# Order of input transfers, layer-norm statistics and state readouts in a fused sequence-mixing and FFN layer

### Which function is being tuned?

```python
def attn(x, proj_in_w, proj_in_b, proj_out_w, proj_out_b, A, B_w, C_w, D_param):
    x_proj = x @ proj_in_w.T + proj_in_b                  # 2048 x 2048
    delta = softplus(x_proj @ B_w.T)                      # 16 states
    sigA = sigmoid(A)
    def step(h, inp):
        x_t, d_t = inp
        h = h * sigA + x_t[:, :, None] * d_t[:, None, :]
        return h, h.sum(axis=1) @ C_w.T + D_param * x_t
    y = scan(step, 0, over time)
    return y @ proj_out_w.T + proj_out_b + x

def ffn(x, w_gate, w_up, w_down, s_gate, s_up, s_down):   # int8, 2048 x 8192
    gate = silu((x @ w_gate) * s_gate)
    return ((gate * ((x @ w_up) * s_up)) @ w_down) * s_down

x = x + layernorm(attn(layernorm(x), ...))
x = x + layernorm(ffn(layernorm(x), ...))                 # out
```

### What was edited?

SyncE queues all twelve x transfers without waiting for weights; GpSimd's first eight weight loads are released by the arrival of parts of x. ScalarE makes the first 8 casts of window 1 and all 16 of window 2. TensorE's statistics of windows 1 and 2 move ahead of projections that wait for weights. The 32 state readouts leave the shared sequence: they write banks 4 to 7, two in turn for each half, and each is issued between the matmuls of a tap group or an output projection.

```diff
+COPIED = (0, 8, 16)
 def inproj_groups():
-    early = [(0, 0), (1, 0), (2, 0), (3, 0)]
-    early += [(t, 1) for t in range(4)]
-    early += [(t, w) for t in (4, 5, 6) for w in (0, 1)]
+    early = [(t, w) for w in (0, 1) for t in range(3)]
+    early += [(t, w) for t in (3, 4, 5) for w in (0, 1)]
     early += [(t, 2) for t in range(4)]
...
 def read_groups():
...
-    for i in range(2, NG):
-        g += [("tap", 2, i)] + [("y", 0, t) for t in range(4 * i - 8, 4 * i - 4)]
-    g += [("out", 0, 0)]
-    for t in range(1, 5):
-        g += [("out", 0, t)] + [("y", 1, s) for s in range(4 * t - 4, 4 * t)]
-    g += [("out", 0, t) for t in range(5, 12)]
+    g += [("tap", 2, i) for i in range(2, NG)]
+    g += [("out", 0, t) for t in range(12)]
...
+Y_IN_TAP = {1: {9: 0, 14: 1}}
+Y_IN_TAP.update({g: {4: 3 * g - 4, 9: 3 * g - 3, 14: 3 * g - 2} for g in range(2, NG)})
+Y_IN_OUT = {0: {2: 14, 5: 15}}
+Y_IN_OUT.update({t: {4 * i + 2: 4 * t - 4 + i for i in range(4)} for t in range(1, 5)})
...
     def sync_program(e):
         for w, (m0, m1) in enumerate(MAINW):
-            if w == 1:
-                ring_wait(e, 0)
-            if w == 2:
-                ring_wait(e, 2)
             for q in range(4):
...
     def gpsimd_program(e):
         e.wait_ge(x_in[0][2], 16)
-        for n in range(3):
+        ring_load(0)
+        e.wait_ge(x_in[1][0], 16)
+        ring_load(1)
+        e.wait_ge(x_in[1][2], 16)
+        ring_load(2)
+        e.wait_ge(x_in[2][1], 16)
+        for n in range(3, R):
             ring_load(n)
-        e.wait_ge(x_in[1][2], 16)
-        for n in range(3, 7):
-            ring_load(n)
-        e.wait_ge(x_in[2][2], 16)
-        ring_load(7)
...
     # ScalarE, ln1_squares(w)
                 e.activation(out=XPj(j, m0 + PAD, a1), in_=Xj(j, m0, m1),
                              func=AF.Square).then_inc(l1_sq, 1)
+                if j < COPIED[w]:
+                    e.copy(out=XNj(j, m0 + PAD, a1), in_=Xj(j, m0, m1)).then_inc(l1_copy, 1)
...
     # VectorE, ln1_casts(w)
-            for j in range(DT):
+            for j in range(COPIED[w], DT):
...
     # VectorE, taps of window 2 and what follows
-        tap(2, 1)
-        for g in range(2, NG):
+        for g in range(1, NG):
+            for t in Y_IN_TAP[g].values():
+                y_state(0, t)
             tap(2, g)
-            for t in range(4 * g - 8, 4 * g - 4):
-                y_state(0, t)
-        out_evict(0, 0)
-        for t in range(1, 5):
-            out_evict(0, t)
-            for s in range(4 * t - 4, 4 * t):
-                y_state(1, s)
+        for n in range(5):
+            for t in Y_IN_OUT[n].values():
+                y_state(1 if n else 0, t)
+            out_evict(0, n)
...
     # TensorE
         ln1_stats(0)
         in_proj_j([0], 0)
+        ln1_stats(1)
         in_proj_t(1, [0])
         in_proj_t(2, [0])
-        ln1_stats(1)
-        in_proj_t(3, [0])
-        in_proj_j([0, 1, 2, 3], 1)
+        in_proj_j([0, 1, 2], 1)
+        ln1_stats(2)
+        in_proj_t(3, [0, 1])
         in_proj_t(4, [0, 1])
         in_proj_t(5, [0, 1])
-        ln1_stats(2)
-        in_proj_t(6, [0, 1])
         in_proj_j([0, 1, 2, 3], 2)
         for t in range(4, DT):
-            in_proj_t(t, [2] if t < 7 else [0, 1, 2])
+            in_proj_t(t, [2] if t < 6 else [0, 1, 2])
...
     # TensorE, tap(k, g); out_proj likewise with Y_IN_OUT
+                if k == 2 and g > 0 and j in Y_IN_TAP[g]:
+                    y_state(0, Y_IN_TAP[g][j])
...
-        def y_state(w, ts):
-            e.wait_ge(ss_act, w + 1)
-            for t in ts:
-                p = rg_bank(RG[("y", w, t)])
-                e.matmul(p[:, 0:512], RT(N_CW)[0:16, t * 128:(t + 1) * 128], SST[w],
-                         start=True, stop=True).then_inc(grp_mm, 1)
+        def y_state(w, t):
+            if t < 2:
+                e.wait_ge(ss_act, w + 1)
+                e.wait_ge(dr_vec, 4)
+            else:
+                e.wait_ge(y_out, 16 * w + t - 1)
+            e.matmul(pb[4 + 2 * w + t % 2][:, 0:512], RT(N_CW)[0:16, t * 128:(t + 1) * 128], SST[w],
+                     start=True, stop=True).then_inc(y_mm, 1)
```

More of the change, by code:

```diff
@@ L46, in inproj_groups @@
 def inproj_groups():
-    early = [(0, 0), (1, 0), (2, 0), (3, 0)]
-    early += [(t, 1) for t in range(4)]
-    early += [(t, w) for t in (4, 5, 6) for w in (0, 1)]
+    early = [(t, w) for w in (0, 1) for t in range(3)]
+    early += [(t, w) for t in (3, 4, 5) for w in (0, 1)]
     early += [(t, 2) for t in range(4)]
-    late = [(t, w) for t in range(4, DT) for w in ((2,) if t < 7 else (0, 1, 2))]
+    late = [(t, w) for t in range(4, DT) for w in ((2,) if t < 6 else (0, 1, 2))]
     return early, late
@@ L330, in build_program @@
     sig_exp, sig_vec = sem("sig_exp"), sem("sig_vec")
-    l1_cast, l1_sq, l1_stat = sem("l1_cast"), sem("l1_sq"), sem("l1_stat")
+    l1_cast, l1_copy, l1_sq, l1_stat = sem("l1_cast"), sem("l1_copy"), sem("l1_sq"), sem("l1_stat")
     l1_mean, l1_act, l1_var = sem("l1_mean"), sem("l1_act"), sem("l1_var")
@@ L337, in build_program @@
     grp_mm, grp_out = sem("grp_mm"), sem("grp_out")
+    y_mm, y_out = sem("y_mm"), sem("y_out")
     tap_done, ss_mm, ss_act = sem("tap_done"), sem("ss_mm"), sem("ss_act")
@@ L488, in gpsimd_program @@
             e.dma_start(out=WX[:, i * 2048:(i + 1) * 2048], in_=d_wout[8 + i]).then_inc(wx_in[i], 16)
-        e.wait_ge(grp_mm, RG[("y", 1, 15)] + 1)
+        e.wait_ge(y_mm, 32)
         ring_load(N_CW + R)
@@ L565, in scalar_program @@
         ln1_rstd(0)
+        ln1_squares(1)
         e.wait_ge(const_in, 80)
-        for t in range(3):
[L568 to L572, removed]
+        xp_evict(0, 0)
+        ln1_rstd(1)
+        xp_evict(1, 0)
+        xp_evict(2, 0)
+        ln1_squares(2)
+        for t in range(3):
             xp_evict(t, 1)
-        for t in (4, 5):
+        ln1_rstd(2)
+        for t in (3, 4, 5):
             xp_evict(t, 0)
             xp_evict(t, 1)
[L577 to L580, removed]
         for t in range(4):
@@ L901, in y_state @@
         def y_state(w, t):
-            i = RG[("y", w, t)]
             c0 = PAD + 512 * w
-            e.wait_ge(grp_mm, i + 1)
+            e.wait_ge(y_mm, 16 * w + t + 1)
             e.scalar_tensor_tensor(out=XPj(t, c0, c0 + 512), in0=XPj(t, c0, c0 + 512),
-                                   scalar=DCOL[:, t:t + 1], in1=pb[i % 4][:, 0:512],
-                                   op0=ALU.mult, op1=ALU.add).then_inc(grp_out, 1)
+                                   scalar=DCOL[:, t:t + 1],
+                                   in1=pb[4 + 2 * w + t % 2][:, 0:512],
+                                   op0=ALU.mult, op1=ALU.add).then_inc(y_out, 1)
         def out_evict(w, t):
@@ L1314, in ln1_stats @@
             for j in range(DT):
-                e.wait_ge(l1_cast, 16 * w + j + 2)
+                if j < COPIED[w]:
+                    e.wait_ge(l1_copy, sum(COPIED[:w]) + j + 1)
+                else:
+                    e.wait_ge(l1_cast, 16 * w - sum(COPIED[:w + 1]) + j + 2)
                 e.matmul(pb[bs][:, 0:n], AVGB, XNj(j, a0, a1), start=j == 0, stop=j == DT - 1)
@@ L1392, in tap @@
                              start=j == 0, stop=j == DT - 1)
-            m.then_inc(grp_mm, 1)
+                if j == DT - 1:
+                    m.then_inc(grp_mm, 1)
+                if k == 2 and g > 0 and j in Y_IN_TAP[g]:
+                    y_state(0, Y_IN_TAP[g][j])
         def state_sum(w):
@@ L1414, in out_stat @@
             if t == 0:
-                e.wait_ge(dr_vec, 4)
-                e.wait_ge(ss_act, 2)
+                e.wait_ge(y_out, 16 * w + 16)
             e.wait_ge(grp_out, RG[("out", w, t)] + 1)
@@ L1438, in out_proj @@
                 if t == 0:
-                    e.wait_ge(grp_out, RG[("y", w, j)] + 1)
+                    e.wait_ge(y_out, 16 * w + j + 1)
                 if j == 8 and n >= 2 and n != 18 and n != 19:
@@ L1448, in out_proj @@
                              start=j == 0, stop=j == DT - 1)
-            m.then_inc(grp_mm, 1)
+                if j == DT - 1:
+                    m.then_inc(grp_mm, 1)
+                if w == 0 and t < 5 and j in Y_IN_OUT[t]:
+                    y_state(1 if t else 0, Y_IN_OUT[t][j])
             if w == 1 and 3 <= t <= 9:
@@ L1458, in tensor_program @@
         state_sum(0)
-        tap(2, 1)
         ring_wait(e, N_CW)
-        for g in range(2, NG):
+        for g in range(1, NG):
             tap(2, g)
-            y_state(0, range(4 * g - 8, 4 * g - 4))
         out_proj(0, 0)
@@ L1467, in tensor_program @@
             out_proj(0, t)
-            y_state(1, range(4 * t - 4, 4 * t))
         for w, t in OUT_SEQ[5:18]:
```

### What does the profiler show before the change?

How to read it: one execution, slowest core, us unless ns; L and a number is a source line. 1 busy time by engine, 2 the same in 40 slices (tenths; PEclk the granted TensorE clock), 3 DMA queues, 4 the chain that set the end, 5 groups by cost and what they waited for, 6 DMA issues and landing times.

```text
span 1612.4 us, 24199 instructions; the slowest of 8 cores (1607.3 to 1612.4 us)
## 1 busy us (share of the span) xinstructions
PE 1542.5 (96%) x7656; PEld 750.7 (47%) x7656; DVE 995.0 (62%) x1789; ACT 391.8 (24%) x696; POOL 145.3 (9%) x260
## 2 busy tenths in 40 slices
PE   4799999999999999999999999999999999999995
PEld 2456653444444444444444444444444444444484
DVE  5442144277764767556767777667767766654686
ACT  2334201143411222112222211222221122222342
POOL 0000000000111000000000000100100100101022
PEclk8999999999999999999999999999999999999998
DMA  8626305142643222452222367322235652236279
GB/s 198 138 44 105 64 1 92 27 170 90 222 146 131 79 105 79 176 191 105 79 105 79 106 250 269 133 105 79 79 131 208 246 200 78 79 105 213 89 154 148
DMA packets 81689, 205.45 MB, mean 127 GB/s; under 512 B 6160, under 2 KB 21904, under 8 KB 81568
## 3 DMA queue, kind: packets, MB, share of 16 engines
q0 software_dynamic: 40080, 133.78, 29.2%
q1 hardware_dynamic: 40624, 69.74, 12.4%
q10 hardware_dynamic: 864, 0.39, 0.1%
HBM read 124.78 MB, written 41.94 MB: 103 GB/s over the span
## 4 chain that ended last, share of the span: by engine, by line
PE 90%; DMA 3%; DVE 3%; issue 2%; ACT 1%; DVEq 0%; SPq 0%; ACTq 0%; POOLq 0%
PE pb L1536 60%; PE pb L1492 7%; PE pb L1352 6%; PE pb L1446 6%; PE pb L1601 5%; PE pb L1391 3%; DMA XT<-xT 2%; DMA RING<-w_in_t 1%; PE pb L1340 1%; PE pb L1377 0%; PE pb L1429 0%; PE pb L1408 0%; DVE XP L905 0%; PE pb L1420 0%; PE pb L1418 0%
## 5 line engine op out<-in xcount | busy, mean ns | idle before, releaser
L1536 PE MATMUL pb<-XF,GSUM 128*128 128x512 bf16 x1344 | 299.9, 379 | 1.8 <-DVE SN L1114 1.8
L1536 PE MATMUL pb<-FUS,GSUM 128*128 128x512 bf16 x960 | 212.1, 379 | 0.0
L1536 PE MATMUL pb<-XN,GSUM 128*128 128x512 bf16 x896 | 211.7, 379 | 0.1
L1536 PEld LDWEIGHTS pb<-XF,GSUM 128*128 128x128 bf16 x1344 | 131.4, 98 | 160.6 <-issue 2.3
L1536 PE MATMUL pb<-XF,RING 128*128 128x512 bf16 x896 | 203.2, 379 | 1.4 <-DVE FUS L1002 1.4
L734 ACT COPY SN<-pb 128x512 f32<-128x512 f32 x80 | 46.8, 585 | 468.0 <-PE pb L1536 468.0
L1536 PEld LDWEIGHTS pb<-FUS,GSUM 128*128 128x128 bf16 x960 | 93.9, 98 | 113.3
L471 POOL DMA_DIRECT2D RING<-wgu_q x144 | 76.0, 532 | 746.5 <-PE pb L1536 284.2
L1536 PEld LDWEIGHTS pb<-XF,RING 128*128 128x128 bf16 x896 | 87.6, 98 | 107.3 <-issue 1.9
L1536 PEld LDWEIGHTS pb<-XN,GSUM 128*128 128x128 bf16 x896 | 87.6, 98 | 106.0 <-issue 0.5
L1492 PE MATMUL pb<-XN,RING 128*128 128x512 bf16 x512 | 112.5, 379 | 1.8 <-DVE FR L1002 1.2
(11 more groups left out here) (162 smaller groups left out, 1848.8 us busy)
## 6 DMA issues: line engine op xcount, KB each, us to landing
RING<-wgu_q POOLq DMA_DIRECT2D x144, 512.0 KB, 4.1
RING<-wd_q POOLq DMA_DIRECT2D x56, 512.0 KB, 4.2
y_part<-XNF SPq DMA_DIRECT2D x24, 1024.0 KB, 4.4
XNF<-y_part SPq DMA_DIRECT2D x16, 1024.0 KB, 6.3
RING<-w_in_t POOLq DMA_DIRECT2D x16, 512.0 KB, 14.5
out_xT<-XT SPq DMA_DIRECT2D x16, 512.0 KB, 3.6
XT<-xT SPq DMA_DIRECT2D x8, 720.0 KB, 18.1
RING<-w_out_t POOLq DMA_DIRECT2D x10, 512.0 KB, 5.1
```

The lines of the kernel that those rows point to most:

```text
L1536: m = e.matmul(pb[bank][:, 0:512], wt[:, p * 128:(p + 1) * 128], rhs(u, f, p), start=start and p == 0, stop=stop and p == 7, skip_group_ch ...
```

### What were the times without the change?

| | |
|---|---|
| median of 3 runs | 1613.03 us (1612.47 to 1615.64) |
| profiled execution, its span on the slowest core | 1613.92 us, 1612.4 us |
| spans of the 8 cores | 1607.3 to 1612.4 us |
| TensorE busy | 1542.5 us (96%) |
| VectorE, ScalarE busy | 995.0 us (62%), 391.8 us (24%) |

### Faster or slower?

Change in run time: -1.0%.

The changed kernel takes 1596.60 us (median of 4 runs, 1593.37 to 1600.11) against 1613.02 us: 16.4 us less, ratio 0.9897 with a 95% interval of 0.9882 to 0.9913. The predicted time was 1589 us, so the time lies inside the range, and two thirds of the expected gain of 24 us came. Executions in which the cores of one die were held at a lower clock are left out of every time here, which leaves some of the experiments with two or three runs.

What follows compares the result with a forecast made beforehand. TensorE loses time in the input and readout phases of the first 280 us; everything else is bound by its matmuls. 1613 - 12 - 13 = 1588 us, leaned up to 1589 us for shared DMA engines; range 1582 to 1599 us.

Steps and rivals of the forecast that it cites:

- these two stretches: Input phase and readout phase within the first 280 us, keeping TensorE from its pace: gains of 12 and 13 us.
- the statistics of the second window: Input phase: statistics of window 1 run at about 36 us instead of 43, with its x near 34 us.
- The feared starving of weight tiles behind the queued x: Input phase: tiles 0 to 2 some 30 us late, kernel slower at about 1618 us; chance of slower 0.02.
- what spreading the readouts costs: Readout phase, 187.49 to 280.36 us: 15 us lost, spreading removes most; output matmuls 0.216 us each undisturbed; 13 us gained.
- VectorE's pace: Readout phase: VectorE has about 3.3 us a tap group against 3.0 on TensorE, so 2 us of loss stay.
- the early projection groups: Input phase: they end near 88 us with 528 matmuls left, which is 480 left at 95 us: 12 us gained.
- queued at once: Input phase: x transfers queued at once, so x of window 1, before landed at 42.66 us, comes near 34 us.

### Why was the prediction right about the gain and too high about its size?

**The main cause of the measured gain.** Two separate losses of TensorE shrank. With the readouts alone changed the kernel took 1606.0 us beside 1614.1 (8.1 us less), with the input phase alone 1604.8 (9.3 us less), and both together gave 16.4 us. At the readouts TensorE no longer waits for VectorE to empty shared banks (6.6 us of such waits in the trace before, none after), and its granted clock, 0.94 and 0.93 in the two windows from 200 to 280 us, stays at 1.00. Whether the separate banks or the spreading does more was not run. In the input phase the statistics of the second and third windows run while weights are still arriving, over x that arrives earlier: on the median core they start at 35.9 and 58.6 us, before at 42.2 and 80.2. The B projection, the first work behind the input projection, then starts at 168.3 us on the median core against 177.7; with the old transfers and the new order, on another chip, it started at 172.4.

**What held.** The prediction forecast faster, named these two stretches and nothing else, and put the statistics of the second window at about 36 us, where they came at 35.9 on the median core. The feared starving of weight tiles behind the queued x was mild: TensorE waited 4.8 to 8.3 us for the first tile on seven cores, but the first projection, which had waited for VectorE before, ended at 34.4 to 37.9 us against 34.6 to 36.7.

**First step that failed: what spreading the readouts costs.** In the taps, readouts and first output projections the prediction counted 15 us lost and left 2 us of that for VectorE's pace, a gain of 13. The stretch from the first tap to the last statistics of the output projections gave 8.4 (202.3 to 193.9 us). The prediction priced a readout at 0.216 us, as any matmul of 512 columns, wherever it stands. Between matmuls of 128 rows the 16-row readout takes 0.32 us, and the group of taps behind it 0.10 us more: some 0.2 us for each of 32 readouts, about 6.5 us by these spacings. With the readouts padded with zeros to 128 rows, the readout fell to 0.22 us, five taps from 0.84 to 0.73, and the stretch to 188.3 us: 5.6 us less, and 14.0 less than before the change, about what the prediction had summed. The old order paid less of this, since it had the readouts in groups of four: three in a row took 0.75 us, which leaves the 0.10 us more to one of them. What the old order paid in all was not measured. The Trainium skill, "TensorEngine Tiling (Array Packing)", section "Key Properties", says that changing the tiling mode drains TensorE. It does not say that a plain matmul of 16 rows counts as such a mode; the trace would fit that, as the weights of the other row count were not loaded ahead: the load began with its matmul, and 0.15 us ahead of it with equal rows.

**Second step that failed: one core's chain taken for the kernel.** The prediction followed the chain of the core that was slowest before, put the end of the early projection groups near 88 us and summed a gain of 12 us. It compared a late core before with a core without delay after: between the median cores the input phase gave 9.4 us. The B projection would start at 168 us by its figures, and the median core met that at 168.3 by luck, for two errors cancelled: seven cores ended the early groups at 87.6 to 92.4 us, median 90.7, and 512 matmuls are left there, not the 528 counted (with 512 its own figures give a gain of 14.5). The time is that of the slowest of eight cores. The one that was slowest before did start its B projection 14.3 us earlier, 165.8 against 180.1; but another was slowest after, and started it at 174.6 us, since its last piece of x landed only at 66.7 us. That is 5.5 us between the slowest of each execution. In two of four runs one core stood about 6 us behind the median core. Holding back five weight tiles until all of x had landed left the slowest core 1.6 to 2.9 us behind in three runs, yet the time at 1596.0 us; whether the core's own weight loads delay that piece is not settled. Of the 25 us summed, the readouts thus fell short by 4.6, the input phase of the median core by 2.6, and some 1.4 is what is left for the slowest core's lag.

**What a part of the change did not bring.** Half of the casts moved to ScalarE. With all of them back on VectorE the statistics of the third window took 5.0 to 5.1 us in place of 5.3 to 6.7, and the B projection started at 166.0 us on the median core of another chip, against 168.3: no part of the gain is seen to come from moving these casts.

### What carries over to other kernels?

Small matmuls that are spread among large ones to hide their evictions did best here with the same number of rows as their neighbours and zeros in the rest; in a group of readouts one after the other, only the ends meet a switch. Look in the trace at whether the weight load runs ahead of its matmul. When transfers are on the path of several cores, sum up the median and the slowest core apart, since the core that ends last before the change need not be the one after it.

### What did the hardware show that was not expected?

A switch between matmuls of 16 and 128 rows cost about 0.1 us on each side, 5.6 us over 32 readouts. Queueing twelve transfers at once was not at once, against the prediction's "queued at once": on the slowest core SyncE's issuing went on until 33.3 us, and the issue of one transfer alone stands in the chain for 11 us (start us, us, what):

```profile
13.29 3.39 SPq L392
16.68 0.04 issue
16.73 11.12 SPq L392
```

The last transfer was thus issued only when half of the second window's x was in: ScalarE got its second quarter at 30.6 us and its third at 34.3.
